# A recurrence, group norm and two attention and expert layers on eight cores: work beside the recurrence rearranged, and two products made 128 rows high

### What does this kernel compute?

```python
x = x + skip(row_lstm(masked_conv(x)))      # 16 rows, one after the other: gates from row r's input and row r-1's state
x = x + (Av^T-and-Ah mixing of group_norm(x))   # Av, Ah: products of 16 reflections I - 2 v v^T / (v.v)
t = tokens(x)                               # 256 tokens of 96 channels for each image
for layer in (2, 3):
    t = t + attention(layernorm(t))         # causal, 6 heads of 16
    h = gelu(einsum("btc,ech->ebth", layernorm(t), w1) + b1)
    y = einsum("ebth,ehd->ebtd", h, w2) + b2[:, None, None, :]   # 4 experts
    t = t + einsum("bte,ebtd->btd", top2_weights, y)
```

### Which lines change?

The lists of rows that say beside which step a piece of work runs are altered; the reflections run three, three and then two to a step, one step later at first; rounding of the expert weights starts two steps later in layer 0, one in layer 1; the selections are spread over two steps, the image transposed at row 9; the sums over the spatial map are taken from its two factors, copied and multiplied out on VectorE in place of ScalarE's copy; the mixing's first half is cut in two column halves for each image. The skip product and the bias product take 128 rows of their tiles where they took 48 and 2; the rows of `b2_split` beyond the two hold zeros from a memset on GpSimd.

```diff
 ROWS = 128
-SKIP_ROWS = ((0, 4), (4, 8), (8, 12), (12, 15), (15, 16))
-STAT_ROWS = ((0, 12), (12, 15), (15, 16))
+SKIP_ROWS = ((0, 4), (4, 8), (8, 11), (11, 15), (15, 16))
+STAT_ROWS = ((0, 11), (11, 15), (15, 16))
...
         ws = part(lstm_w, LSTM_AT, "ws").rearrange("p (t q m) -> p t q m", t=2, q=NGATE)
-        wskip = part(lstm_w, LSTM_AT, "wskip", slice(0, FEAT))
+        wskip = part(lstm_w, LSTM_AT, "wskip")
         bskip = part(lstm_w, LSTM_AT, "bskip", slice(0, C))
...
         ones = sb("ones", [128, C])
+        map_sum = sb("map_sum", [C, 2 * W])
         mix_ones = sb("mix_ones", [C, T])
...
         b2_high = sb("b2_high", [2, LAYERS, NE * C], F32R)
-        b2_split = sb("b2_split", [2, LAYERS, NE, C], F32R)
-        ones_r = sb("ones_r", [2, HALF], F32R)
+        b2_split = sb("b2_split", [ROWS, LAYERS, NE, C], F32R)
+        ones_r = sb("ones_r", [ROWS, HALF], F32R)
         act_h = sb("act_h", [128, B, 3, T])
...
             "refl_step", "refl_start", "refl_mm", "refl_copied", "spatial_done"))
-        img_tr, img_copied, mix_mm, ones_mm, ones_copied = (sem(n) for n in (
-            "img_tr", "img_copied", "mix_mm", "ones_mm", "ones_copied"))
+        img_tr, img_copied, mix_mm, ones_mm, sums_copied, ones_copied = (sem(n) for n in (
+            "img_tr", "img_copied", "mix_mm", "ones_mm", "sums_copied", "ones_copied"))
         gn_part, gn_step, gn_mm, gn_pow, gn_centred, mix_add, mix_tr, tok_first = (sem(n) for n in (
...
         MASKED_W = 2
-        SETUP_N = 14
+        SETUP_N = 15
         REFL_STEPS = 5 + 2 * H
-        REFL_ROWS = range(2, 2 + H // 2)
+        REFL_PLAN = (None, None, None, (0, 3), (3, 6), (6, 8), (8, 10), (10, 12), (12, 14), (14, 16)) + (None,) * 6
         GATE_STEPS = 13
-        ROUND_ROWS = ((2, 4), (7, 10))
+        ROUND_ROWS = ((3, 6), (9, 11))
         ATT_CUTS = (0, QKV // 2, QKV)
...
         SKIP_BANK = (4, 5)
-        REFL_BANK = 6
+        REFL_BANK = 7
         IMG_T_BANK = (6, 0)
-        ONES_BANK = 6
+        ONES_BANK = 7
         MIX_BANK = (7, 6)
...
                               (mask_t[G1:G1 + 1, 1, 0:G1 - 1].bitcast(F32), 1.0),
-                              (mask_s[G1:, 1, G1 - 1:].bitcast(F32), MASKED), (vals[:, :, :, D + 1:VD], 0.0))):
+                              (mask_s[G1:, 1, G1 - 1:].bitcast(F32), MASKED), (b2_split[:].bitcast(F32), 0.0), (vals[:, :, :, D + 1:VD], 0.0))):
                 if n:
...
                             round_weights(l, which, r - ROUND_ROWS[l][which])
-                if r == 10:
+                if r == 11:
                     act.wait_ge(refl_mm, 1)
...
                                          ).then_inc(refl_copied, 1)
-                if r == 11:
+                if r == 10:
                     copy_image(0)
-                if r == 14:
-                    act.wait_ge(ones_mm, 1)
-                    nc.scalar.activation(mix_ones[:], bank[ONES_BANK][0:C, 0:T], ACT.Copy).then_inc(ones_copied, 1)
             load_table(1, ACT.Exp)
...
                 mm(bank[SKIP_BANK[g % 2]][0:C, 0:(r1 - r0) * BW].rearrange("c (b h w) -> c h b w", h=r1 - r0, b=B), wskip,
-                   hid[0:FEAT, r0 + 1:r1 + 1, :, 1:W + 1], start=True, stop=True).then_inc(skip_mm, 1)
+                   hid[:, r0 + 1:r1 + 1, :, 1:W + 1], start=True, stop=True).then_inc(skip_mm, 1)
...
-            def mix(k, b):
+            def mix(k, b, at=0, n=T):
                 pe.wait_ge(img_copied, k + 1)
-                if k == 0 and b == 1:
+                if k == 0:
+                    pe.wait_ge(spatial_done, TB)
+                if k == 0 and b == 0:
                     pe.wait_ge(ones_copied, 1)
-                last = mm(bank[MIX_BANK[b]][0:C, 0:T], image_T[:, k, b, :], spatial[:, k, :],
-                          start=k == 0, stop=k == TB - 1, skip_group_check=True)
+                last = mm(bank[MIX_BANK[b]][0:C, at:at + n], image_T[:, k, b, :], spatial[:, k, at:at + n],
+                          start=k == 0 and at == 0, stop=k == TB - 1, skip_group_check=True)
                 if k == TB - 1:
...
-            def map_sums(k):
-
-                pe.wait_ge(spatial_done, TB)
-                last = mm(bank[ONES_BANK][0:C, 0:T], ones[:], spatial[:, k, :], start=k == 0, stop=k == TB - 1)
-                if k == TB - 1:
-                    last.then_inc(ones_mm, 1)
+            def select_rows(k):
+
+                last = mm(bank[REFL_BANK][:, k * W:(k + 1) * W], select[:, k, :], refl[:], start=True, stop=True)
+                if k == 2:
+                    last.then_inc(refl_mm, 1)
+
+            def map_sums():
+
+                pe.wait_ge(refl_copied, 1)
+                sums = bank[ONES_BANK][0:C, 3 * W:5 * W]
+                mm(sums, ones[:], refl_rows[:, 0:2, :].rearrange("p k w -> p (k w)"), start=True, stop=False,
+                   skip_group_check=True)
+                mm(sums[:, W:2 * W], ones[:], refl_rows[:, 2, :], start=False, stop=True, skip_group_check=True
+                   ).then_inc(ones_mm, 1)
...
                         skip(g)
+                if r == 9:
+                    pe.wait_ge(skip_add, 2)
+                    pe.wait_ge(const_loaded, 16)
+                    transpose_image(0)
                 if r == 10:
...
                     pe.wait_ge(refl_step, REFL_STEPS)
-                    pe.wait_ge(const_loaded, 16)
-                    for k in range(3):
-                        last = mm(bank[REFL_BANK][:, k * W:(k + 1) * W], select[:, k, :], refl[:], start=True, stop=True)
-                    last.then_inc(refl_mm, 1)
+                    select_rows(0)
+                    select_rows(1)
                 if r == 11:
-                    pe.wait_ge(skip_add, 2)
-                    pe.wait_ge(refl_copied, 1)
-                    transpose_image(0)
+                    select_rows(2)
+                if r == 12:
+                    map_sums()
                 if r in (12, 13):
-                    pe.wait_ge(img_copied, 1)
-                    map_sums(r - 12)
+                    mix(0, 1, (r - 12) * HALF, HALF)
                 if r in (14, 15):
-                    mix(0, r - 14)
+                    mix(0, 0, (r - 14) * HALF, HALF)
             skip(len(SKIP_ROWS) - 1)
...
                         pe.wait_ge(y_added[b], NE * l + e - 1)
-                    mm(out, ones_r[:], b2_split[:, l, e, :].unsqueeze(1).to_broadcast([2, TB, C]), start=True, stop=False,
+                    mm(out, ones_r[:], b2_split[:, l, e, :].unsqueeze(1).to_broadcast([ROWS, TB, C]), start=True, stop=False,
                        skip_group_check=True)
...
+            def separate_sums():
+                dve.wait_ge(ones_mm, 1)
+                copy(map_sum[:], bank[ONES_BANK][0:C, 3 * W:5 * W]).then_inc(sums_copied, 1)
+                dve.wait_ge(sums_copied, 1)
+                across, down = map_sum[:, 0:W], map_sum[:, W:2 * W]
+                stt(mix_ones[:].rearrange("c (h w) -> c h w", h=H), down.unsqueeze(2).to_broadcast([C, H, W]),
+                    1.0 / HALF, across.unsqueeze(1).to_broadcast([C, H, W]), ALU.mult, ALU.mult).then_inc(ones_copied, 1)
+
             def round_b2(l):
...
                 dve.wait_ge(b2_rounded, LAYERS)
-                stt(b2_split[:, l, :, :].rearrange("p e d -> p (e d)"), b2_high[:, l, :].bitcast(F32),
+                stt(b2_split[0:2, l, :, :].rearrange("p e d -> p (e d)"), b2_high[:, l, :].bitcast(F32),
                     part(const, CONST_AT, "negb", slice(0, 2)), part(ffn_w[l], FFN_AT, "b2", slice(0, 2)), ALU.mult, ALU.add
...
                     dve.wait_ge(lstm_loaded, 16)
-                    tt(wskip, wskip, part(lstm_w, LSTM_AT, "mskip", slice(0, FEAT)), ALU.mult).then_inc(masked_w, 1)
+                    tt(wskip[0:FEAT, :], wskip[0:FEAT, :], part(lstm_w, LSTM_AT, "mskip", slice(0, FEAT)), ALU.mult).then_inc(masked_w, 1)
+                if r == 2:
                     dve.wait_ge(refl_step, 1)
...
                     nc.vector.reciprocal(refl_coef[:], refl_coef[:]).then_inc(refl_step, 1)
-                if r in REFL_ROWS:
-                    reflect_dot(2 * r - 4)
-                    reflect_add(2 * r - 4)
-                    reflect_dot(2 * r - 3)
+                if REFL_PLAN[r]:
+                    first, end = REFL_PLAN[r]
+                    for j in range(first, end - 1):
+                        reflect_dot(j)
+                        reflect_add(j)
+                    reflect_dot(end - 1)
...
                 if r == 11:
+                    low_part(0, 0, 1)
+                    low_part(0, 1, 0)
+                if r == 12:
                     spatial_map(0)
                     spatial_map(1)
-                if r == 12:
-                    low_part(0, 0, 1)
-                    low_part(0, 1, 0)
                 if r == 13:
                     low_part(0, 1, 1)
+                    separate_sums()
                 if r == 15:
...
-                if r in REFL_ROWS:
-                    reflect_add(2 * r - 3)
```

(2 more changed lines are left out.)

### What did one profiled run look like?

One profiled execution on the slowest core, in us unless ns is written; L12 is line 12 of the kernel. 1 busy time (PEld: TensorE's weight loads), 2 busy tenths in 40 slices (PEclk: granted clock), 3 DMA queues, 4 the chain that ended last, 5 costly groups with the idle time before them and its releaser, 6 DMA issues.

```text
span 172.9 us, 3618 instructions; the slowest of 8 cores (164.7 to 172.9 us)
## 1 busy us (share of the span) xinstructions
PE 152.0 (88%) x1375; PEld 123.4 (71%) x1375; DVE 93.6 (54%) x363; ACT 82.3 (48%) x222; POOL 32.4 (19%) x85
## 2 busy tenths in 40 slices
PE   6368677899986998888999999899799999999993
PEld 4267566776645886655889998686676668889981
DVE  2477678555666597823485775554471221842521
ACT  3144664653742557391644456412814804553541
POOL 7420000000013005345210500004220343013000
PEclk9955555555555699999999999755975569999998
DMA  4999800000000000000000000000000000000001
GB/s 114 243 299 313 312 18 6 0 4 0 0 0 2 0 4 0 2 4 0 0 0 4 0 2 4 0 0 2 0 4 0 0 0 0 4 0 0 0 4 46
DMA packets 1377, 6.00 MB, mean 35 GB/s; under 512 B 176, under 2 KB 400, under 8 KB 1104
## 3 DMA queue, kind: packets, MB, share of 16 engines
q1 hardware_dynamic: 1200, 5.54, 10.7%
q10 hardware_dynamic: 160, 0.23, 0.5%
HBM read 5.57 MB, written 0.20 MB: 33 GB/s over the span
## 4 chain that ended last, share of the span: by engine, by line
PE 70%; DMA 9%; DVE 8%; ACT 5%; POOL 3%; issue 3%; SPq 1%; DVEq 0%
PE psum L817 14%; DMA ffn_w<-in_ffn 9%; PE psum L798 4%; PE psum L527 4%; PE psum L752 4%; PE psum L802 3%; PE psum L799 3%; PE psum L560 3%; PE psum L813 3%; PE psum L588 3%; PE psum L667 2%; PE psum L741 2%; PE psum L671 2%; PE psum L668 2%; ACT probs_T L443 2%
## 5 line engine op out<-in xcount | busy, mean ns | idle before, releaser
L460 ACT ACTIVATE act_h<-psum,ffn_w 128x256 f32<-128x256 f32 x48 | 22.5, 474 | 23.0 <-PE psum L802 23.0
L817 PE MATMUL psum<-ffn_w,act_h 128*128 128x96 f32 x192 | 30.4, 286 | 0.0
L817 PEld LDWEIGHTS psum<-ffn_w,act_h 128*128 128x128 f32 x192 | 26.0, 197 | 1.7
L560 PE MATMUL psum<-hid,lstm_w 112*48 112x32 f32 x120 | 10.4, 270 | 8.1 <-DVE hid L1041 7.9
L798 PE MATMUL psum<-xh,w_high 128*128 128x256 f32 x48 | 17.3, 361 | 0.2
L560 PEld LDWEIGHTS psum<-hid,lstm_w 112*48 112x48 f32 x120 | 8.5, 184 | 11.9 <-DVE hid L1039 9.5
L527 PE MATMUL psum<-idle 128*128 128x512 f32 x31 | 13.8, 586 | 1.5 <-DVE idle L926 1.5
L1112 DVE TENSOR_REDUCE blk_max<-psum 128x6 f32<-128x768 f32 x12 | 11.2, 952 | 5.4 <-PE psum L706 5.4
L802 PE MATMUL psum<-xl,w_high 128*128 128x256 f32 x48 | 13.6, 284 | 0.0
L428 ACT ACTIVATE neg_high<-psum,const 112x256 fp32r<-112x256 f32 x24 | 10.0, 477 | 7.5 <-PE psum L671 7.5
L799 PE MATMUL psum<-xh,w_low 128*128 128x256 f32 x48 | 13.5, 280 | 0.0
(11 more groups left out here) (170 smaller groups left out, 348.0 us busy)
## 6 DMA issues: line engine op xcount, KB each, us to landing
ffn_w<-in_ffn SPq DMA_DIRECT2D x2, 1544.0 KB, 17.1
att_w<-in_att SPq DMA_DIRECT2D x2, 432.0 KB, 12.3
const<-in_const SPq DMA_DIRECT2D x1, 761.5 KB, 8.6
lstm_w<-in_lstm SPq DMA_DIRECT2D x1, 252.4 KB, 6.1
lstm_w<-in_lstm SPq DMA_DIRECT2D x1, 252.0 KB, 4.5
image<-in_x ACTq DMA_DIRECT2D x1, 192.0 KB, 4.7
out<-out_sb SPq DMA_DIRECT2D x2, 96.0 KB, 1.7
vecs<-in_vecs ACTq DMA_DIRECT2D x1, 34.0 KB, 5.8
```

The costliest lines, as they stand in the source:

```text
L460: nc.scalar.activation(act_h[:, b, i % 3, :], own_bank(b, HIDDEN[i % 2])[:, 0:T], ACT.Gelu, bias=part(ffn_w[l], FFN_AT, "b1")[:, i:i + 1]) ...
L560: mm(gate_out(r, q), ws[:, 1, q, :], hid[:, r, :, 2:W + 2], start=False, stop=False, skip_group_check=True)
L817: last = mm(out[:, t, :], act_h[:, b, i % 3, t * HALF:(t + 1) * HALF], part(ffn_w[l], FFN_AT, "w2")[:, i * C:(i + 1) * C], start=False, st ...
```

### How long did it take before?

| what | value |
|---|---|
| time, median of 3 runs | 173.05 us (172.77 to 174.04) |
| the profiled execution's own time | 174.6 us |
| its span, slowest core (core 4) | 172.9 us |
| spans of the eight cores | 164.7 to 172.9 us |
| TensorE busy | 152.0 us (88%) |
| VectorE, ScalarE busy | 93.6 us, 82.3 us |

### Did it help?

The edit saved 3.9% of the run time.

The changed kernel takes 166.52 us (median; 165.80 to 167.01) against 173.52 us for the kernel before in the runs beside it. The ratio is 0.9607 with a 95% interval of 0.9543 to 0.9672: 7.0 us less, where 2.1 us and an estimated 0.6 us for the clock were forecast. The profiled execution took 166.78 us, its span 165.1 us on core 2.

A forecast was written before the change was run, and what follows sets the result against it. The 16-step recurrence, then the slowest core's later stages, were taken to set the end. Removing 2.9 us less 0.8 added gave 2.1, plus an estimated 0.6 for the clock: 170.4 us, range 168.2 to 172.2.

The forecast's parts named there:

- an estimated 0.6 us for the clock: TensorE in the slowest core: 128-row products may lift its clock, an estimated 0.6 us less.
- the pool fill and the taller products: Zero rows filled on GpSimd, skip and bias products made 128 rows: no columns added, so no time.
- 2.9 us removed: Recurrence: weight rounding 0.6, split row selections 0.7, map sums 0.9 and mixing in halves 0.7 us less.
- 0.8 us added: Recurrence: three reflections, some 0.2 us in each of two steps; spatial map and separated sums, 0.4 us.
- where the expert weights were waited for: Recurrence step rounding the first expert weights: 2.82 us instead of 2.23; rounding two steps later takes away 0.6.
- map sums: Two recurrence steps, 1.10 us each: products of 32 and 16 columns save an estimated 0.9 us beyond TensorE's idle share.
- 0.2 us for each step with three reflections: Two recurrence steps: a third reflection adds about 0.45 us of VectorE work against 0.28 idle, some 0.2 us each.
- 0.4 for the map and the sums: Recurrence: the spatial map beside a skip addition, and the separated sums, add an estimated 0.4 us.
- The way to the slower side: Slowest core's second attention: one more 5 us stretch at lower clock, 175 us; slower by over 1%, chance 0.07.

### Why was the prediction wrong?

**The main cause, missed.** The prediction said that the pool fill and the taller products "cost no columns, so nothing", and gave the 128 rows an estimated 0.6 us through the clock. That is the step that failed. Making the bias product 128 rows high, by itself, took the kernel from 173.65 to 167.33 us; the changed kernel with only that product back at 2 rows took 171.99 us instead of 166.5. Each of the 16 bias products of 2 rows cost about 0.36 us more than one of 128: 0.09 us before it starts, 0.19 to 0.20 us before the next product starts, and 0.07 us over the four that follow. With 64 rows the kernel took 172.10 us, with 65 rows 166.51 us, and a second product of 2 rows right behind the first added only 0.11 us, as a second one of 128 rows did. So the cost belongs to the passage between products of 64 rows or 2 and these products of 128, and a count of columns cannot see it. The Trainium skill, in TensorEngine Tiling (Array Packing), Key Properties, says: "Changing tiling mode (not just tile) drains the TensorE". Its list of configurations has 64 rows and 128 rows as different modes; the late starts, and the border between 64 and 65 rows, agree with it. The Trainium skill, in TensorE: Matmul & The Clock Gate, under "Why this matters for your kernels", also says that a single product of 32 rows takes the time of one of 128; the second product's 0.11 us at 2 rows and at 128 agrees.

The page before had it in plain view. Its chain by line gave the bias product 3% of 172.9 us (rounded to a whole per cent), some 5.2 us for 16 products of 192 columns, 0.3 us each, while products of 256 columns beside it started 0.12 us apart.

**The recurrence: right in kind, near in size.** Forecast were 2.9 us removed from the 16 steps of the recurrence less 0.8 us added, net 2.1. The changed kernel with the bias product back at 2 rows, which has the rearrangement and not the taller bias product, was 1.7 us faster than the kernel before; over the eight cores the median of the recurrence itself is 1.6 us shorter. Both terms were too small, and the second more so; the net came near in part because the two errors cancel. The steps exceed the undisturbed 2.23 us by 3.65 us in all before (median of the cores) and by 2.00 us after, 1.75 us of it in steps that the change lengthened or left long. In core 7 the 4.4 us of before are 1.52 us where the expert weights were waited for (0.59 us in core 4, where the forecast read it, 0.01 us in core 3; the load lands at other times in other cores), 0.92 us at the row selections, 0.96 us and 0.29 us beside the two map sums, 0.29 us beside the first mixing, and 0.37 us in the first step, where a write of the state took longer (last section).

The map sums were mis-sized, and a part of what was removed had another cause. The chain of waits before, core 4, around the first map sum (36.43 to 37.53 us):

```profile
35.77 0.67 PE psum L574 x2
...
38.95 1.10 PE psum L596 x2
```

A map sum took 1.10 us on the path, of which TensorE's idle 0.81 us hides all but 0.29 us; the second one lengthened its step by just that. The first had the skip product (L574) of 0.67 us in the same step, and 0.29 and 0.67 make the 0.96. So the two sums cost 0.58 us and not 0.9, and moving the skip product one row earlier, for which the forecast had no term, took the other 0.67 us out of that step.

After, core 7 has the 1.75 us alone. VectorE's timeline of the kernel after, cell updates of core 7 (columns: start, duration; the step is the distance of two starts):

```profile
9.87 0.19 DVE L1045 TENSOR_TENSOR i_kept<-zero_gf,i_cell 48x32 f32<-48x32 f32 x1 [0.23 <-ACT zero_gf L371]
...
12.67 0.19 DVE L1045 TENSOR_TENSOR i_kept<-zero_gf,i_cell 48x32 f32<-48x32 f32 x1
...
15.11 0.19 DVE L1045 TENSOR_TENSOR i_kept<-zero_gf,i_cell 48x32 f32<-48x32 f32 x1
```

Undisturbed steps take 2.23 us, as before. The first step with three reflections takes 2.80 us, the second 2.44, and the one with the spatial map 2.85 (30.89 to 33.74 us): 0.57, 0.21 and 0.62 us. Two more exceed it, by 0.16 us (the step with the first piece of the selections) and by 0.19 us (the one with the map sums). Forecast were 0.2 us for each step with three reflections and 0.4 for the map and the sums. In the first of them 0.38 us of the 0.57 are a scan that took 0.66 us where it takes 0.28 otherwise (told in the last section); without it both steps with three reflections come to the forecast 0.2.

The chain of waits of the kernel after, core 2, shows TensorE's side: the selections (L595) in two pieces, then the map sums (L603, L605).

```profile
30.99 0.96 PE psum L595 x4
...
33.95 0.54 PE psum L595 x2
...
35.91 0.46 PE psum L603 x2
36.37 0.29 PE psum L605 x2
```

The selections had 1.40 us on the path in one step before and have 0.96 and 0.54 us in two; a map sum had 1.10 us in each of two steps, and the sums now have 0.46 and 0.29 us in one, with 0.56 us of mixing in the same step. The moved skip product, 0.57 us, stands in the step of the second piece.

**The taller skip product gave nothing.** By the shapes in the trace it went from 48 rows to 112, not 128. Core 7, the skip product of 128 columns, before and after:

```profile
26.25 0.74 PE L574 MATMUL psum<-hid,lstm_w 48*96 48x128 f32 x2
```

```profile
24.65 0.74 PE L572 MATMUL psum<-hid,lstm_w 112*96 112x128 f32 x2
```

It starts 0.31 us after the group of products ahead (25.94 and 24.34 us) and takes 0.74 us either way, and the next row's products start 0.80 us behind it either way (27.05 and 25.45 us); those wait for the state too, so only the entry tells. A small height among tall products therefore does not cost the 0.36 us everywhere. Why it shows nothing here is open; the products ahead of it, unlike those in the experts, differ from it in their output partitions as well (48 and 96).

**The clock: no gain from the rows.** The 0.6 us for it had no row behind it, and no run shows it. Before, five of the eight cores show a granted clock of about half for some stretch between 110 and 145 us, after again five between 115 and 140 us; fastest and slowest core lie 8.2 and 7.9 us apart. From the last bias product of the first layer to the first one of the second, core 7, recorded at the full clock, took 28.04 us before and 27.66 us after. Core 3 before and cores 4 and 6 after, with one long stretch at the lower clock, took 33.97 and 33.60 us: 5.9 us more in both kernels. Only the slowest core of before took longer, 35.24 us with two such stretches; whether the change had a part in that cannot be told from one execution. The way to the slower side, one more stretch of the slowest core at the lower clock, did not happen either.

**Together.** The bias product gives 6.3 us alone and 5.5 us on top of the rest; the rest gives 1.7 us alone and, on top of the bias product, 0.8 us (167.33 to 166.5). Both ways of adding agree with the whole of 7.0 us within what the slowest of eight cores scatters by (165.4 to 167.9 us with the bias product alone). The change to the recurrence was forecast nearly right, and it is the smaller quarter of what was measured.

### What carries over to other kernels?

Look at how many partitions each product contracts over, next to its neighbours on TensorE: one of 2 rows amid products of 128, and of the same output partitions, cost 0.36 us here, one of 64 as much, and zero rows up to 65 or more took that away for one memset. Read it off the distance between starts, not from the columns: a product whose start and whose follower's start both come late is being paid for at its edges. Do not take it for granted at every such place: the skip product gained nothing by its rows. Where short products must stay, it can pay to put them side by side: the second of two bias products of 2 rows added 0.11 us, no more than a tall one. The kernel after still has products of 48 and 64 rows in its attention, amid ones of 128; what they cost was not measured.

### What did the runs show of the hardware?

**The cost of a passage between heights**, 0.36 us for there and back at the 2.4 GHz level, with the border between 64 and 65 rows, was not expected. It was measured in the experts, among products with 128 output partitions.

**VectorE's scan takes longer beside a GpSimd product.** A scan is an instruction in which each element is worked out from the one before; here it updates the cell. Core 7 after, the step of 2.80 us, then core 0 before:

```profile
10.06 0.61 POOL L298 TENSOR_TENSOR refl_vecs<-vecs,refl_coef 32x256 f32<-32x256 f32 x1
10.16 0.66 DVE L1048 TENSOR_TENSOR_SCAN i_cell<-zero_gf,i_kept 48x64 f32<-48x64 f32 x1
```

```profile
9.63 0.28 DVE L1027 TENSOR_TENSOR_SCAN i_cell<-zero_gf,i_kept 48x64 f32<-48x64 f32 x1
...
9.73 0.61 POOL L297 TENSOR_TENSOR refl_vecs<-vecs,refl_coef 32x256 f32<-32x256 f32 x1
```

In core 7 the scan takes 0.28 us in every other step and 0.66 us in this one, in which it starts 0.10 us after GpSimd's product of the reflections with their coefficients and ends 0.15 us after it; in the other seven cores it is 0.65 or 0.66 us, in the same place. Before, the scan of core 0 started 0.10 us ahead of the same GpSimd product (9.73 to 10.34 us) and kept its 0.28 us, and no core has a longer scan there. By these rows, moving the coefficients one row later cost 0.38 us of the 0.57 us above. In its first step core 7 before shows the like: a write of the state (6.76 us), also with two inputs, took 0.56 us where it takes 0.19, beside another GpSimd product (6.66 to 7.26 us). This was read from the traces and not tried by itself. The Trainium skill, GPSIMD Engine Reference, Specifications, names contention with VectorE instructions that have two SBUF inputs, and the scan is one.

**A recorded clock of 1.00 beside products at half speed.** Core 7 before, the window of 55 to 60 us (the column with 1.00 is PEclk), and products of 256 columns in it:

```profile
55.00:60.00 5.00, 4.87 (x36) 4.40 (x34) 2.93 (x6) 2.87 (x8) 0.00 (x0) 1.00 0.01 2
```

```profile
56.38 0.41 PE L667 MATMUL psum<-xh,qkv_high 128*112 128x256 f32 x1
56.59 0.41 PE L668 MATMUL psum<-xh,qkv_low 128*112 128x256 f32 x1
...
57.12 0.28 PE L668 MATMUL psum<-xh,qkv_low 128*112 128x256 f32 x1
57.24 0.28 PE L671 MATMUL psum<-xl,qkv_high 128*112 128x256 f32 x1
```

They start 0.21 us apart (the 1.2 GHz level) until 57.00 us and 0.12 us apart behind it (the 2.4 GHz level), while the record says 1.00 for the whole window. After, the same core's projections start at 51.46 us and speed up only at 55.2 us, 3.7 us into them instead of 2.0; that is enough for the 0.4 us that this core lost between the recurrence and the experts. Here the spacing of equal products is a better witness of the clock than the recorded figure.
